# Mamba-2 block on eight cores: the past factors' exponential in two halves, chunks turned late half first, and a fourth pair of raw weight places

### Which function is being tuned?

```python
xn = layernorm(x)                                   # x: (1, 1024, 512)
proj = xn @ in_proj_w.T                             # gate 8192 | hBC 10240 | dt 128
hBC = silu(causal_conv4(hBC) + conv_b)              # hs | B | C, 8 groups of 16 heads
dt = clip(softplus(dt + dt_bias), 0, 100)
A_dt = dt * -exp(A_log)
# y[l] = sum over s <= l of  C[l].B[s] * exp(sum of A_dt from s+1 to l) * dt[s] * hs[s]
y = Y_diag + Y_off + hs * D                         # own chunk of 128 rows, and all chunks before
g = groupnorm(y * silu(gate)) * norm_w
s = g @ out_proj_w.T
ff = (silu(xn @ W_gate.T) * (xn @ W_up.T)) @ W_down.T
out = x + s * silu(ff)
```

### What does the change do?

ScalarE's exponential of the past sums, one instruction over 7 chunks, becomes two: chunks 4 to 6, then chunks 0 to 3, each after its own part of TensorE's sums. `turn_tile` goes through chunks 4 to 7 and then 0 to 3, for every tile. For the first tile it waits for the first exponential ahead of chunk 4 and for the second ahead of chunk 0. VectorE's product with dt waits for both. The ring of raw weights has four pairs of places where it had three, so pair q may be loaded once the low parts of pair q-4 are made.

```diff
-RAW_PAIRS = 3
+RAW_PAIRS = 4
...
                     act.activation(e_cum[:, :], src[:, 0:P], ACT.Exp).then_inc(cum_act, 1)
-                    act.wait_ge(behind_mm, 1)
-                    act.activation(fac[:, 0:PRE, :].rearrange("p z h -> p (z h)"), flip[:, 0:OWN], ACT.Exp).then_inc(cum_act, 1)
+                    for k, zs in enumerate((slice(ST // 2, PRE), slice(0, ST // 2))):
+                        act.wait_ge(behind_mm, k + 1)
+                        act.activation(fac[:, zs, :].rearrange("p z h -> p (z h)"), flip[:, zs.start * P:zs.stop * P],
+                                       ACT.Exp).then_inc(cum_act, 1)
...
-                dve.wait_ge(cum_act, 2)
+                dve.wait_ge(cum_act, 3)
                 dve.tensor_tensor(fac[:, 0:PRE, :], fac[:, 0:PRE, :], by_chunk(dt)[:, 0:PRE, :], ALU.mult).then_inc(fac_set, 1)
...
-                mm(flip[:, half * P:(PRE - 2) * P], ones[:, :], suffix[:, half * P:(PRE - 2) * P], start=False, stop=True)
+                mm(flip[:, half * P:(PRE - 2) * P], ones[:, :], suffix[:, half * P:(PRE - 2) * P], start=False,
+                   stop=True).then_inc(behind_mm, 1)
                 mm(flip[:, 0:half * P], ones[:, :], suffix[:, 0:half * P], start=False, stop=True).then_inc(behind_mm, 1)
...
                 pe.wait_ge(silued, n + 1)
-                pe.wait_ge(cum_act, 2)
                 passed(pe, flip_out, n)
...
-                for z in range(ST):
+                for z in (*range(ST // 2, ST), *range(ST // 2)):
+                    if n == 0 and z % (ST // 2) == 0:
+                        pe.wait_ge(cum_act, 2 if z else 3)
```

### What did one profiled run look like?

The page is one execution under the profiler, slowest core; times in us unless marked ns, Lnnn a source line. Parts: engine busy times, 40 slices in busy tenths (PEclk is TensorE's granted clock), DMA queues, the critical chain, the costliest instruction groups (busy, mean ns, idle before and its releaser), DMA issues.

```text
span 740.2 us, 13139 instructions; the slowest of 8 cores (737.2 to 740.2 us)
## 1 busy us (share of the span) xinstructions
PE 729.5 (99%) x3752; PEld 612.3 (83%) x3752; DVE 627.9 (85%) x712; ACT 454.6 (61%) x703; POOL 564.5 (76%) x385
## 2 busy tenths in 40 slices
PE   7989999999999999999999999999999999999998
PEld 7768888888888888888888888888888888888874
DVE  5788999888898898888897888888898888888865
ACT  3765875567646675567646676476746676567640
POOL 2756796578984899668984899668993899658970
PEclk9999999999999999999999999999999999999999
DMA  6524345022230244122230233212240233332360
GB/s 164 175 85 175 102 127 171 29 86 87 85 143 30 86 144 152 48 79 86 93 143 30 85 115 141 88 58 86 93 164 29 87 109 102 115 113 82 110 210 18
DMA packets 20949, 76.31 MB, mean 103 GB/s; under 512 B 2704, under 2 KB 3344, under 8 KB 19600
## 3 DMA queue, kind: packets, MB, share of 16 engines
q1 hardware_dynamic: 19008, 65.98, 27.3%
q10 hardware_dynamic: 1872, 9.50, 3.4%
HBM read 75.15 MB, written 0.33 MB: 102 GB/s over the span
## 4 chain that ended last, share of the span: by engine, by line
PE 84%; DVE 4%; DMA 4%; issue 3%; POOL 3%; ACT 2%; SPq 1%; ACTq 0%; DVEq 0%; POOLq 0%
PE proj L1163 47%; PE bank L1152 11%; PE bank L1258 9%; PE flip L1316 7%; PE bank L1266 4%; DMA raw<-weights 2%; PE flip L1318 2%; POOL w_lo L447 2%; DMA x_dt<-x 1%; PE bank L1163 1%; DVE u L1006 1%; PE proj L1303 1%; PE bank L1271 1%; ACT w_hi L551 1%; PE proj L1258 1%
## 5 line engine op out<-in xcount | busy, mean ns | idle before, releaser
L447 POOL TENSOR_TENSOR w_lo<-raw,w_hi 128x512 fp32r<-128x512 f32 x219 | 323.7, 1506 | 50.0 <-ACT w_hi L551 50.0
L1006 DVE SCALAR_TENSOR_TENSOR u<-proj,cv,u 128x1021 f32<-128x1021 f32 (+2 forms) x216 | 276.0, 1278 | 19.9 <-ACT u L616 3.8
L486 POOL TENSOR_TENSOR xw_lo<-xw,xw_hi 128x896 fp32r<-128x896 f32 x63 | 134.7, 2139 | 81.6 <-ACT xw_hi L680 81.6
L1163 PE MATMUL proj<-xn_hi,w_lo 128*128 128x512 f32 x568 | 155.5, 396 | 0.5 <-DVE u L1006 0.5
L551 ACT ACTIVATE w_hi<-raw 128x512 fp32r<-128x512 f32 x225 | 128.0, 622 | 40.6 <-DMA raw<-weights 38.4
L1163 PE MATMUL proj<-xn_hi,w_hi 128*128 128x512 f32 x568 | 152.4, 390 | 0.0
L1163 PE MATMUL proj<-xn_lo,w_hi 128*128 128x512 f32 x568 | 152.3, 390 | 0.0
L687 ACT ACTIVATE th<-u 128x1024 f32<-128x1024 f32 x72 | 76.0, 1056 | 110.0 <-DVE u L1006 110.0
L1015 DVE SCALAR_TENSOR_TENSOR u<-th,u 128x1024 f32<-128x1024 f32 x72 | 129.2, 1795 | 9.3 <-ACT th L687 9.3
L1163 PEld LDWEIGHTS proj<-xn_lo,w_hi 128*128 128x128 f32 x568 | 106.7, 188 | 22.7
L1163 PEld LDWEIGHTS proj<-xn_hi,w_hi 128*128 128x128 f32 x568 | 106.7, 188 | 22.4
(11 more groups left out here) (191 smaller groups left out, 866.5 us busy)
## 6 DMA issues: line engine op xcount, KB each, us to landing
raw<-weights SPq DMA_DIRECT2D x115, 512.0 KB, 3.7
cum_rows<-cum_heads ACTq DMA_DIRECT2D x8, 1024.0 KB, 7.7
cum_rows<-weights_out SPq DMA_DIRECT2D x2, 1024.0 KB, 7.4
u<-weights SPq DMA_DIRECT2D x2, 512.0 KB, 5.4
u<-x ACTq DMA_DIRECT2D x2, 256.0 KB, 5.8
u<-x SPq DMA_DIRECT2D x2, 256.0 KB, 5.6
th<-weights SPq DMA_DIRECT2D x1, 512.0 KB, 3.4
th<-x ACTq DMA_DIRECT2D x1, 256.0 KB, 9.7
```

What stands on the lines that cost most here:

```text
L447: pool.tensor_tensor(w_lo[:, j % RING, :], raw[:, j % (2 * RAW_PAIRS), :], w_hi[:, j % RING, :].bitcast(F32), ALU.subtract).then_inc(lo_po ...
L486: pool.tensor_tensor(xw_lo[:, :, c:c + P], xw[:, t % 2, :].rearrange("p (z c) -> p z c", c=P), xw_hi[:, :, c:c + P].bitcast(F32), ALU.subt ...
L1006: dve.scalar_tensor_tensor(out=u[n % 2][:, back:S], in0=proj[n % 2][:, 0:S - back], scalar=cv[:, 5 * n + j:5 * n + j + 1], in1=u[n % 2][:, ...
L1163: last = mm(d, a[:, k, :], v[:, k, cols], start=(j == 0 and k == 0), stop=(j == 2 and k == KT - 1))
```

### How long did it take before?

| | before |
|---|---|
| time, median of 3 runs | 741.46 us (741.43 to 743.62) |
| the profiled execution's own time | 742.08 us |
| its span, slowest core | 740.2 us (cores: 737.2 to 740.2) |
| TensorE busy | 729.5 us (99%) |
| VectorE busy | 627.9 us (85%) |
| GpSimd busy | 564.5 us (76%) |
| ScalarE busy | 454.6 us (61%) |

### What was expected?

TensorE, busy 99% of the span, was taken as the bound, so its idle time counts: 741.46 - 1.2 (first turn) - 0.5 (opening) - 0.85 (clock) = 738.9 us, with 737.0 to 741.2 us in 8 of 10 cases.

### Faster or slower?

Change in run time: -0.22%.

The kernel after takes 739.54 us (median of 9 runs, 738.99 to 741.33) against 741.46 us of the kernel before (9 runs, 740.51 to 743.62). The ratio is 0.9978, with a 95% interval of 0.9968 to 0.9987: faster by 0.22%, or 1.6 us by the ratio and 1.9 us by the medians.

The account below looks back on a forecast made before the run.

Parts of the forecast that it names:

- Term 1: First turn: with the exponential split, about 1.2 of TensorE's 1.26 us idle goes, and VectorE moves along.
- nothing afterwards should give it back: After the first turn, the opening and the clock stretch: the summed gain to 738.9 us stays, as TensorE hardly waits again.
- Term 2: Opening: a fourth pair of places lets the load ScalarE waits 2.26 us for go early; counted 0.5 us.
- Term 3: Around and after the idle stretch, core 6's lowered clock costs about 1.7 us; less idle saves half, 0.85 us.
- The rival: Opening: the earlier fourth load takes bandwidth from ScalarE's awaited pair, nearly 4 us; about 744 us; slower by over 0.3%: 0.07.

### Why was the prediction right in its time and wrong in its sum?

The forecast was 738.9 us, in a range of 737.0 to 741.2 us, and faster; measured were 739.54 us and a ratio of 0.9978 (0.9968 to 0.9987). The time and the direction came out, the sum behind them did not. It took 1.2 us for the split exponential, 0.5 us for the opening and 0.85 us for the clock, 2.55 us together. Measured were about 0.05, about 1.14 and between 0.2 and 0.7 us. That a term far too large and one too small partly cancel is luck.

In what follows, a tap is one of the multiply-adds of the convolution, the turn is TensorE's work on tile 0 that waited for the exponential, and the product of tile 3 is the multiplication by the weights that TensorE does next. Cores at full clock are those whose granted clock is listed as 1.000; their spans are means.

**The main cause of the gain is the fourth pair of raw weight places, in the first 30 us of the run.** With that constant alone in the old kernel the time falls from 741.35 to 739.80 us, ratio 0.9984 (0.9975 to 0.9993), and the cores at full clock take 736.77 us where they took 737.91 us; the whole change brings them to 736.72 us. In core 5 of the kernel before ScalarE stood 2.25 us for raw tiles whose load was issued only at 27.5 us, as it waited for a place; with four pairs the load is issued within the 3.4 us that follow 15.45 us, ScalarE's first tap runs 1.13 us earlier, and VectorE keeps that lead until its taps of tile 1, which hold TensorE's product of tile 3. Only the opening counts: over the whole run ScalarE's waits for raw tiles fell in core 5 from 41.2 to 1.5 us with the four pairs alone, but the spans at full clock became shorter by 1.14 us, and by 1.14 us the product of tile 3, near 55 us, already started earlier.

That ScalarE could not do the tap, whose operands were ready (TensorE's product of tile 0 ended at 30.27 us), ahead of the waiting copy is its order of instructions: the tap starts at 31.97 us right behind the copies, which started at 30.91 us. The Trainium skill, "TensorE: Matmul & The Clock Gate", section "Architectural detail: the array is 16× 32×32, not 1× 128×128", says that ScalarE and VectorE take their queues strictly first in, first out; the trace agrees.

**Term 1, "of the 1.26 us about 1.2 goes", with VectorE moving along: the wait went as described, the gain did not come.** The two halves took 0.49 and 0.60 us as estimated (0.45 and 0.6), and the turn lost its wait. (The 0.9 us for "four products" was read off a row that a window had cut at ten records, in the core of lower clock; eight chunks are sixteen records and took 2.02 us at full clock, so four took 1.0 us. Nothing hangs on it.) But with the split and the new order alone, three pairs of places, the turn starts 0.92 us earlier and the product behind it 0.16 us; cores at full clock take 737.89 us, as before (737.91). The step that failed is "VectorE, which next waits for this turn, moves with it". VectorE first had its taps of tile 1 to finish, and those waited for nothing of the turn. TensorE's next product needs their PSUM, and in the trace of before it started only 0.64 us behind the end of the taps, when 0.33 us is the least that any profile here shows. That distance, 0.3 us, was the most that the exponential could give. The rest came back as waits for taps: 0.3 us in one place before (0.5 us in the core of lower clock), 1.2 to 1.4 us in three places after. So "nothing afterwards should give it back" was wrong too. It was read from TensorE's waits alone; that VectorE was busy 3.90 us of the 4 us from 52 to 56 us stood beside the clock that the prediction took from the same row. With VectorE relieved, by leaving out half of its taps of tile 1 in the kernel after, the product of tile 3 comes 1.07 us earlier and cores at full clock take 735.27 us.

**Term 2, 0.5 us for the opening: right in its mechanism, too small.** It measured 1.14 us alone (737.91 to 736.77 us). The forecast took a wait that it saw on TensorE, for `y_diag` of VectorE, for the worth of the earlier load, and marked it down because "other cores show only 0.3 us". One of the seven others shows 0.3 us; the rest show 0.5 to 0.9 us. Besides, TensorE's wait of 0.5 us for GpSimd's sums ahead of the exponential hung on the same chain and went away with it in seven of eight cores, and VectorE's taps of tile 1 came earlier by as much. What the chain gained, 1.1 us, was to be read from ScalarE: a wait of 2.25 us goes, and its first tap then waits 0.68 us for TensorE's product.

**Term 3, half of 1.7 us for the clock: borne out in kind; its share stays open.** One core of the profile before was granted 0.81 and 0.76 of full clock over 52 to 56 and 56 to 60 us. Looked at in steps of 1 us it had full clock up to 54 us, 0.50 from 55 to 57 us and full clock from 58 us on; of the levels of 2.4 and 1.2 GHz that is the lower one, granted right behind its wait of 1.26 us. Over 27 executions of the kernel before, 21 of 216 cores are listed at 0.998 or less; their mean span is 739.65 us, against 737.91 us for cores at full clock, which is 1.7 us. Of them 10 were the slowest core of their run. With the split and the new order alone it is none of 80 cores, which fits with its median, 0.7 us lower with not one undisturbed core faster. The Trainium skill, same page, section "What's actually happening", has activity as what releases the lower clock; these two kernels agree in direction: less idle time in that stretch, fewer such cores. With the four pairs alone, where the wait of 1.26 us stays, it is 2 of 80, and with the whole change 1 of 72: which of the parts keeps the clock up best is not settled by so few, and only two such cores were traced, so where the others lost their clock is not shown.

**The rival, an earlier load that takes bandwidth from the one ScalarE waits for, at nearly 4 us, did not come at that size, but a part of it may be there.** If ScalarE gets its raw tiles late in the opening, TensorE waits for `ff_h`, which ScalarE makes behind them. With three pairs of places 4 of 16 traced cores show this wait, by 0.7 us at most. With four pairs 8 of 32 show it, and the longest are 0.8, 1.2 and 2.3 us. Where it was 1.2 us, with the four pairs alone, the product of tile 3 came 35.24 us after the start of TensorE's second group of input turns, where the median of the kernel before is 35.36 us and that of this run 34.22 us: almost nothing of the gain was left in that core, and it was the slowest of the eight. Where it was 2.3 us, in the kernel after with half the taps of tile 1 left out, the core was the slowest of its run as well (738.6 us, the others 734.4 to 735.9), and its clock fell behind the wait (a row of its timeline, then two stretches with the engines' busy us, the granted clock, the DMA share and GB/s):

```profile
29.65 1.64 PE L1205 MATMUL flip<-ident,ff_h 128*128 128x128 f32 x8 [2.30 <-ACT ff_h L703]
...
28.00:32.00 4.00, 2.35 (x11) 2.19 (x12) 0.60 (x1) 3.06 (x6) 3.86 (x8) 0.75 0.56 165
32.00:36.00 4.00, 4.00 (x16) 3.24 (x15) 2.10 (x3) 2.81 (x3) 4.00 (x4) 0.83 0.45 166
```

On the average ScalarE starts `ff_h` 6.37 us after TensorE's second group of input turns with three pairs and 6.48 us after it with four, with a standard error of 0.11 us each, so a delay by the fourth load is not shown, nor ruled out for single cores. The price of 4 us was taken from the rate of a stretch that had less to load (131 to 139 GB/s); from 19 to 23 us core 5 of the kernel before moved 251 GB/s.

How the exponential's split, the raw places and the clock share the 1.9 us: about 1.14 us are the places, and about 0.05 us the split on top of them (736.77 to 736.72 us, less than the error of either). The rest is 0.7 us by the medians and 0.4 us by the ratio. The clock of the slowest core is the likely owner, but the mean span of the slowest core falls from 739.42 to 738.18 us with all cores counted and from 738.89 to 737.87 us without those at 0.998 or less, which leaves it only 0.2 us.

### What carries over to other kernels?

When a wait of the busiest engine is taken away, look up in the same rows how far behind the *next* thing it needs its next work starts: here 0.64 us with 0.33 us as the floor, so a wait of 1.26 us was worth 0.3 us at most. Where an engine off the critical path feeds the others and stands for data early in the run, its wait can be worth more than the waits of the busy engine show, as it shifts all chains that hang on it: here a wait of 2.25 us on ScalarE was worth 1.14 us, while some 38 us of the same kind later in the run were worth nothing. Run the parts of a change alone: here a constant in passing made most of the gain, and the rewrite of order and halves next to none.

### What did the runs show of the hardware?

In the profile of the kernel before, one core of eight lost clock behind 0.53 and 1.26 us of idle TensorE some 2 us apart, though the other seven have the same two waits and kept full clock. Over all executions about one core of ten is listed with a lower mean clock (21 of 216), at 1.7 us each; a kernel timed by its slowest of eight cores meets one far more often than in one run of ten: 13 of 27 runs had such a core, and took 741.6 us in the median against 740.7 us of the others.

With three pairs of places and the split, one core stood still for 6 us in the middle of the run, TensorE behind VectorE, with a VectorE instruction shown at 12.36 us that takes 1.2 us elsewhere. A second run of that kernel, which was not traced, has one core of 749.6 us beside seven of 737.0 to 739.6 us, with the same mean clock of 0.991 that the stopped core shows. No row says why; it stays open.
